# First layer up to its attention: one statistics pass for both norms, query and key parts stored and loaded by chunk, late chunks between the maxima

## What was changed

One pass of statistics over x gives both norms of layer 0: the second one's scale and shift are worked out from the same variance (two square roots, one with the squared epsilon), by batch, so that x is loaded in two halves and the rows that the products need come straight from x. The rows of the first norm, which are read only behind the attention, are made on GpSimd between the maxima of halves 2 and 3. The eight query and key products are taken in the order of QK_ITEMS: three early ones (query chunk 0, key chunks 0 and 1) are split by ScalarE and VectorE, and each is stored and loaded as it comes; the other five are copied out raw by ScalarE and split by GpSimd. Four of those five, and two of the four value chunks, run on TensorE between the first units of maxima. A group's query rows are loaded by half, 18 loads ahead of its maxima and 24 for the rest (18 and 6 before). The clearing of the DRAM slots for the sorted tokens moves behind the loads of the first three groups. Part of the zeroing of key rows goes from VectorE to ScalarE, and the splat's columns go behind the maxima. The other hunks rename or merge semaphores.

```diff
 UNITS = HG * QT
 TURN_AT = 4
 FOLD_AT = 2
-MX_LOADS, REST_LOADS = 18, 6
+MX_LOADS, REST_LOADS = 18, 24
+QK_ITEMS = ((0, 0), (1, 0), (1, 1), (0, 1), (1, 2), (0, 2), (1, 3), (0, 3))
+QK_BANK = (2, 3, 0, 1, 0, 1, 2, 3)
+EARLY = 3
+LATE = len(QK_ITEMS) - EARLY
+RAWS = 4
...
     Qs, at = carve(0, [P, RING, HG * T], BF16)
     Ks, at = carve(at, [P, RING, HG * T], BF16)
-    empty_rows, _ = carve(at, [P, MTILES, DI])
     probs, at = carve(at, [P, 2, HG, CH])
     Vg, at = carve(at, [P, RING, MT, HG, 32])
-    parts, _ = carve(at, [P, 2, SPLITS, N], BF16)
-    part_rest, _ = carve(at + SPLITS * N, [P, 2, CH])
     Kh, at = carve(at, [P, RING, HG * CH], BF16)
+    parts, at = carve(at, [P, 2, SPLITS, N], BF16)
+    assert at <= ARENA
+    scratch = xnT_red[:].rearrange("p a n -> p (a n)")
+    raws = scratch[:, 0:RAWS * CH].rearrange("p (i c) -> p i c", c=CH)
+    part_rest = scratch[:, RAWS * CH:(RAWS + EARLY) * CH].rearrange("p (i c) -> p i c", c=CH)
+    empty_rows = scratch[:, 0:MTILES * DI].rearrange("p (k d) -> p k d", d=DI)
     Yraw = [zden[:, 0], zden[:, 1], xnT_red[:, 0], xnT_red[:, 1]]
     Vtok = tmp_tok
     Ytok1 = hT.rearrange("p (t d) -> p t d", d=D)
...
         def load(dst, src, s):
             sp.dma_start(dst, src).then_inc(sem(s), 16)
-        load(x_tok[:], a["L0_attn_token_embeddings"].rearrange("b (n p) d -> p (b n) d", p=P), "x_in")
+        x_rows = a["L0_attn_token_embeddings"].rearrange("b (n p) d -> p (b n) d", p=P)
+        load(x_tok[:, 0:MT], x_rows[:, 0:MT], "x_in0")
+        load(wqkv[:], a["L0_ffn_w_qkv"], "qkv_w_in")
+        for name in ("L0_ffn_ln1_w", "L0_ffn_ln1_b"):
+            load(lncol[name][:], a[name].rearrange("(d o) -> d o", o=1), "qkv_w_in")
+        load(x_tok[:, MT:NT], x_rows[:, MT:NT], "x_in1")
         for name, t in sqd.items():
             load(t[:], a[name], "w_in")
-        load(wqkv[:], a["L0_ffn_w_qkv"], "w_in")
         load(gate_w[:], a["L0_ffn_gate_w"], "w_in")
-        for name, t in lncol.items():
-            load(t[:], a[name].rearrange("(d o) -> d o", o=1), "lncol_in")
+        for name in ("L0_ffn_ln2_w", "L0_ffn_ln2_b"):
+            load(lncol[name][:], a[name].rearrange("(d o) -> d o", o=1), "w_in")
         load(splat[:], a["L0_attn_splat_positions"], "splat_in")
         load(splatT[:], a["splat_positions_T"], "splat_in")
         load(splat_ls[:], a["L0_attn_splat_log_scales"].rearrange("(s o) -> s o", o=1), "splat_in")
...
         load(wproj[:], a["L0_ffn_w_proj"], "w_in")
-        sp.wait_ge(sem("numbers_ready"), 1)
+        sp.wait_ge(sem("consts_ready"), CONSTS)
+        load(Ks[MXROW:MXROW + SPLITS].rearrange("r s (k c) -> r (s k) c", c=P),
+             ones_bf[0:SPLITS].unsqueeze(1).broadcast_to([SPLITS, RING * HG * T // P, P]), "ksrows_one")
+        def store_parts(i):
+            w, c = QK_ITEMS[i]
+            for j in range(SPLITS):
+                to = qs_d[j, :, c].rearrange("d h t -> h d t") if w == 0 else \
+                    ks_d.rearrange("h (j d) t -> j h d t", d=DK)[j, :, :, c * CH:(c + 1) * CH]
+                load(to, parts[:, w, j, c * CH:(c + 1) * CH], f"parts_stored{min(i, EARLY + 1)}")
+        def q_rows(G, at, part, copies, q, s_name):
+            b, g = G // NG, G % NG
+            for i in range(copies):
+                load(Qs[at + i * DK:at + (i + 1) * DK, G % RING, q * HG * CH:(q + 1) * HG * CH],
+                     qs_d[part, :, b * QH + q, g * HG:(g + 1) * HG, :].rearrange("d h t -> d (h t)"), s_name)
+        def k_rows(G, to, at, part, count_, lo, n, s_name):
+            b, g = G // NG, G % NG
+            v = ks_d[g * HG:(g + 1) * HG, part * DK:(part + count_) * DK, b * T + lo:b * T + lo + n]
+            load(to.rearrange("r (h t) -> r h t", h=HG)[:, :, at:at + n], v.rearrange("h r t -> r h t"), s_name)
+        q_of_row = ((0, 0, 3), (24, 1, 2), (40, 2, 1))
+        k_of_row = ((0, 3), (24, 2), (40, 1))
+        rest = ((48, 1, 2), (56, 2, 1), (112, 2, 2))
+        def load_mx_q(G, q, s_name):
+            for at in (0, HALF):
+                for r, part, copies in q_of_row:
+                    q_rows(G, at + r, part, copies, q, s_name)
+        def load_low_keys(G):
+            for r, n in k_of_row:
+                k_rows(G, Ks[r:r + n * DK, G % RING], 0, 0, n, 0, CH, f"mx_in{G % RING}")
+        def load_high_keys(G):
+            for r, n in k_of_row:
+                k_rows(G, Kh[HALF + r:HALF + r + n * DK, G % RING], 0, 0, n, CH, CH, f"mx_in{G % RING}")
+        def load_rest(G):
+            for r, n in k_of_row:
+                k_rows(G, Ks[r:r + n * DK, G % RING], CH, 0, n, CH, CH, f"rest_in{G % RING}")
+            for r, q_part, k_part in rest:
+                q_rows(G, r, q_part, 1, 0, f"rest_in{G % RING}")
+                k_rows(G, Ks[r:r + DK, G % RING], 0, k_part, 1, 0, T, f"rest_in{G % RING}")
+            for r, q_part, k_part in rest:
+                q_rows(G, r, q_part, 1, 1, f"rest_in{G % RING}")
+        def load_group(G):
+            load_mx_q(G, 0, f"mx_in{G % RING}")
+            load_low_keys(G)
+            load_high_keys(G)
+            load_mx_q(G, 1, f"rest_in{G % RING}")
+            load_rest(G)
+        sp.wait_ge(sem("early_parts"), 1)
+        store_parts(0)
+        sp.wait_ge(sem("early_parts"), 2)
+        store_parts(1)
+        sp.wait_ge(sem("parts_stored0"), SPLITS * 16)
+        load_mx_q(0, 0, "mx_in0")
+        sp.wait_ge(sem("early_parts"), 3)
+        store_parts(2)
+        sp.wait_ge(sem("parts_stored1"), SPLITS * 16)
+        load_low_keys(0)
+        sp.wait_ge(sem("parts_stored2"), SPLITS * 16)
+        load_high_keys(0)
+        sp.wait_ge(sem("late_parts"), 1)
+        store_parts(3)
+        sp.wait_ge(sem("parts_stored3"), SPLITS * 16)
+        load_mx_q(0, 1, "rest_in0")
+        sp.wait_ge(sem("ksrows_zero"), 2)
+        load_rest(0)
+        for G in range(1, RING):
+            load_group(G)
+        sp.wait_ge(sem("empty_ready"), 1)
         for tag in FIRST_TILE:
             load(xs_d[tag].rearrange("(k p) d -> p k d", p=P), empty_rows, "slots_cleared")
-        sp.wait_ge(sem("consts_ready"), 1)
-        load(Ks[MXROW:MXROW + SPLITS].rearrange("r s (k c) -> r (s k) c", c=P),
-             ones_bf[0:SPLITS].unsqueeze(1).broadcast_to([SPLITS, RING * HG * T // P, P]), "ksrows_one")
-        for c in range(NCH):
-            sp.wait_ge(sem("parts_ready"), c + 1)
-            for i in range(SPLITS):
-                load(qs_d[i, :, c].rearrange("d h t -> h d t"), parts[:, 0, i, c * CH:(c + 1) * CH], "q_parts_stored")
...
-        sp.wait_ge(sem("q_parts_stored"), NCH * SPLITS * 16)
-        load_mx_q(0)
-        sp.wait_ge(sem("parts_ready"), 2 * NCH)
-        for j in range(SPLITS):
-            load(ks_d.rearrange("h (j d) t -> j h d t", d=DK)[j], parts[:, 1, j, :], "k_parts_stored")
-        sp.wait_ge(sem("k_parts_stored"), SPLITS * 16)
-        sp.wait_ge(sem("ksrows_zero"), 1)
-        load_mx_k(0)
-        load_rest(0)
-        for G in range(1, RING):
-            load_mx_q(G)
-            load_mx_k(G)
-            load_rest(G)
         for G in range(RING, GROUPS):
             sp.wait_ge(sem("scores_done"), (G - RING + 1) * STEPS * 2)
-            load_mx_q(G)
-            load_mx_k(G)
-            load_rest(G)
+            if G == RING:
+                for i in range(1, LATE):
+                    sp.wait_ge(sem("late_parts"), i + 1)
+                    store_parts(EARLY + i)
+            if G == NG:
+                sp.wait_ge(sem("parts_stored4"), (LATE - 1) * SPLITS * 16)
+            load_group(G)
...
             if G >= RING:
                 pool.wait_ge(sem("pv_done"), (G - RING + 1) * STEPS)
+            if G == NG:
+                pool.wait_ge(sem("v_taken"), NCH)
             b, g = G // NG, G % NG
             src = Vtok[:, bass.ds(b * MT, MT), bass.ds(g * HG * DK, HG * DK)]
             pool.tensor_copy(Vg[:, slot, :, :, 0:DK], src.rearrange("p m (h d) -> p m h d", d=DK)) \
                 .then_inc(sem("vg_ready"), 1)
-        pool.wait_ge(sem("v_tok_ready"), 1)
+        def late_parts(i):
+            w, c = QK_ITEMS[EARLY + i]
+            raw, cs = raws[:, i % RAWS], slice(c * CH, (c + 1) * CH)
+            pool.wait_ge(sem("raw_taken"), i + 1)
+            chain(pool.tensor_tensor(raw, raw, parts[:, w, 0, cs], ALU.subtract), st)
+            chain(pool.tensor_copy(parts[:, w, 1, cs], raw), st)
+            pool.tensor_tensor(parts[:, w, 2, cs], raw, parts[:, w, 1, cs], ALU.subtract) \
+                .then_inc(sem("late_parts"), 1)
+        def first_norm(b):
+            for t in range(MT):
+                last = pool.tensor_scalar(xn_tok[:, b * MT + t, :], x_tok[:, b * MT + t, :], lnb[:, b, 0, t:t + 1],
+                                          lnb[:, b, 6, t:t + 1], ALU.add, ALU.mult)
+                if t % 4 == 3:
+                    last.then_inc(sem("xn_ready"), 1)
+        late_parts(0)
+        pool.wait_ge(sem("v_taken"), QH)
         for G in range(RING):
             values(G, G)
```

(280 more changed lines are left out.)

87 lines of the change are left out of this document (27 added, 60 removed).

## The program it belongs to

```python
xn = _layernorm(x, axis=-1)
x = x + _L0_attn_ref(xn, ...) + _L0_ffn_ref(xn, ...)
...
def _msa(x, w_qkv, w_proj):
    b, n, d = x.shape
    qkv = (x @ w_qkv).reshape(b, n, 3, H, DK)
    q = qkv[:, :, 0].transpose(0, 2, 1, 3)
    k = qkv[:, :, 1].transpose(0, 2, 1, 3)
    v = qkv[:, :, 2].transpose(0, 2, 1, 3)
    attn = jnp.einsum('bhnd,bhmd->bhnm', q, k) * (1.0 / np.sqrt(DK))
    attn = jax.nn.softmax(attn, axis=-1)
    y = jnp.einsum('bhnm,bhmd->bhnd', attn, v)
    y = y.transpose(0, 2, 1, 3).reshape(b, n, d)
    return y @ w_proj
...
x = x + _msa(_layernorm(x, ln1_w, ln1_b), w_qkv, w_proj)
x = x + _moe_mlp(_layernorm(x, ln2_w, ln2_b), gate_w, gate_b, w1, w2)
```

## The kernel as it stood

| | us |
|---|---|
| median of 3 runs (1079.23 to 1086.17) | 1080.26 |
| profiled execution, its own time | 1087.41 |
| its span | 1085.7 |
| TensorE busy (84%) | 916.9 |
| VectorE busy (74%) | 808.2 |
| ScalarE busy (57%) | 617.8 |
| GpSimd busy (38%) | 414.4 |

### Its profile

One profiled execution on the slowest core, in us unless ns is written; L12 is line 12 of the kernel. 1 busy time (PEld: TensorE's weight loads), 2 busy tenths in 40 slices (PEclk: granted clock), 3 DMA queues, 4 the chain that ended last, 5 costly groups with the idle time before them and its releaser, 6 DMA issues.

```text
span 1085.7 us, 21937 instructions
## 1 busy us (share of the span) xinstructions
PE 916.9 (84%) x8068; PEld 463.8 (43%) x8069; DVE 808.2 (74%) x1651; ACT 617.8 (57%) x947; POOL 414.4 (38%) x648
## 2 busy tenths in 40 slices
PE   1414899999999999978792979999999999997994
PEld 1200222222222222456791545555555555554983
DVE  6419799999999996242565259889998999986355
ACT  3400577777777778644122556656666666654843
POOL 2000000100000002305352048998788787786232
PEclk9755799999999999976796889999999999998997
DMA  2965012303203000410126201110000000000113
GB/s 62 178 135 109 11 22 46 62 11 62 54 15 67 1 2 2 128 29 32 54 61 196 75 28 31 36 38 27 26 27 26 24 27 23 27 21 16 38 49 96
DMA packets 66666, 53.55 MB, mean 49 GB/s; under 512 B 8436, under 2 KB 58068, under 8 KB 66565
## 3 DMA queue, kind: packets, MB, share of 16 engines
q1 hardware_dynamic: 63493, 46.73, 19.2%
q0 software_dynamic: 3072, 5.48, 1.6%
HBM read 38.21 MB, written 13.69 MB: 48 GB/s over the span
## 4 chain that ended last, share of the span: by engine, by line
PE 68%; DVE 11%; POOL 7%; issue 4%; ACT 4%; DMA 3%; SPq 2%; DVEq 0%; ACTq 0%; POOLq 0%
PE ps L986 11%; PE ps L972 10%; PE ps L939 8%; PE ps L1243 8%; PE ps L1206 7%; PE ps L1107 4%; PE ps L1117 4%; PE ps L1219 3%; PE ps L1194 3%; POOL m_tokens_sorted L532 2%; DVE mx_halves L1377 2%; PE ps L1227 2%; SPq L346 2%; PE ps L1177 1%; DVE stats L1293 1%
## 5 line engine op out<-in xcount | busy, mean ns | idle before, releaser
L1377 DVE TENSOR_REDUCE mx_halves<-ps 128x1 f32<-128x512 f32 x512 | 330.0, 686 | 43.3 <-PE ps L939 37.6
L744 ACT ACTIVATE arena<-ps 128x1024 f32<-128x1024 f32 x256 | 248.1, 1021 | 147.4 <-PE ps L972 147.2
L1554 DVE TENSOR_REDUCE key_max<-ps 128x64 f32<-128x1024 f32 x128 | 156.6, 1223 | 37.5 <-PE ps L1206 32.6
L939 PE MATMUL ps<-arena 48*128 48x512 bf16 x512 | 106.1, 411 | 60.8 <-DMA arena<-k_parts 36.7
L1206 PE MATMUL ps<-arena 64*128 64x256 f32 x1024 | 134.1, 382 | 5.6 <-ACT arena L848 4.6
L856 ACT ACTIVATE arena<-ps 128x1024 f32<-128x1024 f32 x128 | 131.0, 1024 | 12.3 <-PE ps L1227 10.5
L986 PE MATMUL ps<-arena 128*32 128x512 f32 x1024 | 137.2, 608 | 0.6 <-ACT arena L744 0.6
L972 PE MATMUL ps<-arena 123*128 123x512 bf16 x512 | 135.6, 386 | 2.0 <-DMA arena<-max_rows 1.7
L865 ACT ACTIVATE xnT_and_red<-ps 128x256 f32<-128x256 f32 x128 | 49.1, 383 | 131.0 <-DVE xnT_and_red L1583 127.1
L567 POOL CAST max_parts<-neg_max 128x16 bf16<-128x16 f32 x16 | 3.1, 192 | 301.9 <-DVE neg_max L1366 301.9
L939 PEld LDWEIGHTS ps<-arena 48*128 48x128 bf16 x512 | 24.8, 93 | 216.3 <-DVE mx_halves L1377 175.0
(11 more groups left out here) (251 smaller groups left out, 1292.8 us busy)
## 6 DMA issues: line engine op xcount, KB each, us to landing
arena<-v_padded SPq DMA_DIRECT2D x128, 64.0 KB
arena<-q_parts SPq DMA_DIRECT2D x120, 64.0 KB
arena<-in_L_ffn_w SPq DMA_DIRECT2D x2, 2048.0 KB, 8.8
arena<-in_L_ffn_w SPq DMA_DIRECT2D x16, 256.0 KB, 6.5
m_tokens_sorted<-arena SPq DMA_DIRECT2D x2, 1548.0 KB, 16.7
arena<-m_tokens_sorted SPq DMA_DIRECT2D x48, 64.5 KB, 1.8
arena<-k_parts SPq DMA_DIRECT2D x40, 64.0 KB
q_parts<-arena SPq DMA_DIRECT2D x12, 128.0 KB, 2.6
```

Source lines behind the costliest of these rows:

```text
L744: act.activation(probs[:, k % 2, 2 * pair:2 * pair + 2, :], ps[:, 2 * pair:2 * pair + 2, :], ACT.Exp, scale=SCALE) \
L939: pe.matmul(ps[:, MX + (r + half) % MXN, :], Qs[side, slot, (qh * HG + h) * CH + q * P:(qh * HG + h) * CH + (q + 1) * P], keys[side, slot, ...
L1377: dve.tensor_reduce(mxh[:, X % 2, i % 2, i // 2:i // 2 + 1], ps[:, MX + r % MXN, :], AX, ALU.max, negate=True).then_inc(sem("ring_taken"), 1)
L1554: dve.tensor_reduce(cmax[:, n % 2].rearrange("p (g s) -> p g s", s=TB), ps[:, t:t + 2, :].rearrange("p a (g s j) -> p (a g) s j", s=TB, j= ...
```

## On the chip

Change in run time: -2.9%.

| | before | changed |
|---|---|---|
| median, us | 1083.22 (1079.23 to 1086.3, 4 runs) | 1051.32 (1050.81 to 1052.59, 4 runs) |
| profiled execution, its own time, us | 1087.41 | 1052.59 |
| its span, us | 1085.7 | 1050.8 |

The ratio is 0.9706, 95% interval 0.9678 to 0.9734: faster.

What follows compares the result with a forecast made beforehand. The prediction took everything ahead of the first score product (112.87 us) as adding to the end, with TensorE busy behind it. Sum: 1080.3 - 41 for the earlier first maximum + 3 for stalls = 1042 us, range 1030 to 1056 us.

Steps and rivals of the forecast that it cites:

- The first maximum near 34 us: Start of the kernel: the first maximum was to start near 34 us, 41 us earlier than at 75.16 us.
- the walk: Start, step by step: first early store at 17 to 18 us, third store landing near 30 us, then the high keys' loads.
- their 3 to 5 us: Start: the high keys' loads were to come 3 to 5 us after the third store's landing near 30 us.
- About 10 us for the norms: Ahead of the products: one norm on half the tokens instead of two whole ones, about 10 us less.
- about 10 us for the five products fewer ahead of the first store: Ahead of the first store: three products split rather than eight, about 10 us less.
- The clearing of the slots: During the scores: with 42 smaller loads a group it might delay maximum rows, some 3 us per later half, ending about 1085 us.
- the 8.60 us transfer of maximum rows: Ahead of the first score: the 16 units of maxima and the 8.60 us transfer of their rows behind them were to stay.
- 2 to 4 us in stalls: Five late products, two value chunks and 42 loads a group instead of 24 might cost 2 to 4 us.
- stays as it is: Behind the first score product, TensorE is busy for 99.02 of 100 us, and this was to remain unchanged.
- The base: The time of the kernel before from which the forecast took its saving: 1080.3 us in the sum.

## Looking back

### Why the prediction was right, and where its sum was off

The forecast was 1042 us, range 1030 to 1056; the changed kernel took 1051.32. Direction and mechanism held: the stretch ahead of the first score product is on the path, and shortening it shortens the end.

The main cause of the gain, shown: the start ahead of the first score is 39.55 us shorter, since statistics by batch stand where two norms over all tokens stood, three products are split ahead of the first loads rather than eight, and the slots are no longer cleared ahead of the first stores. The first maximum (the first product that VectorE's maxima need) starts at 34.04 us where it started at 75.16, the attention ends 39.34 us earlier, and the kernel's span is 34.9 us shorter. Put back, the parts of the old start cost at the first maximum:

| put back | first maximum, us | cost, us |
|---|---|---|
| two norms over all tokens, with their own statistics | 34.04 to 45.90 | 11.86 |
| all eight products split and stored ahead of the first load | 34.04 to 48.13 | 14.09 |
| with that, key parts stored by whole tensors | 48.13 to 50.80 | 2.67 |
| with the norms back, slots cleared ahead of the stores | 45.90 to 57.54 | 11.64 |

They add up to 40.26 of the 41.12 us. They were not all put back at once, so that they simply add was not shown. The cost of the norms holds 1.62 us of waiting for the second half of x, and the clearing's was measured with the first parts ready 0.71 us sooner, so the sum comes so near partly by luck.

Step by step:

- The first maximum near 34 us: it came at 34.04. It was found by walking forward through the new order, each transfer and issue with the time that its like took before. The first store came later than in the walk (18.97 us, not 17 to 18) and the key loads took the low end of their 3 to 5 us (3.36 us from the last store's landing to the first maximum), so the last few tenths are luck.
- About 10 us for the norms and about 10 us for the five products fewer ahead of the first store: 11.86 and 14.09 us, the latter with the stores' own issues. Both mechanisms right, both sizes low.
- The clearing of the slots: the forecast had it only as a risk, since it now runs during the scores. Its place in front of the first stores cost 11.64 us when it was put back there, which the forecast named nowhere; the forward walk had it implicitly. The risk did not come: the stretch from the first score to the attention's end is 339.84 us, and was 339.63.
- That the 8.60 us transfer of maximum rows stays behind the first units: wrong, and worth little. It landed in 5.1 us, ahead of the end of the 26 units that TensorE's queue holds in front of the first score; before, TensorE had idled 1.67 us for it. What held the score was TensorE's queue: with the late products between the first units, 39.28 us from first maximum to first score against 37.71 before.
- "2 to 4 us in stalls": right in size. The late products were to go where TensorE idles; it idled 10.14 us ahead of the first maximum, but they stood behind it. With them moved ahead of the first maximum, the first score came 2.9 us earlier than in a kernel with the changed start on the same chip (68.93 against 71.83 us), and 36.00 us after the first maximum instead of 39.28.
- What is behind the first score "stays as it is": this failed, and is the part of the miss that belongs to the kernel. Behind the attention, 3.6 us were given back. A wait for weights that had long been there was put in front of the norm's square root. By the trace the 1.28 us table load then waits for the variances and stands behind VectorE's statistics, where it had run beside them; that the square root took over the wait for the weights is read from the program's order and not shown. TensorE idled 8.21 us where it had idled 6.88, and the gate products ran 6.99 us at a granted clock of 0.50 where they took 5.02 at 0.72. With that wait alone moved away, the stretch from the attention's end to the first scatter took 45.2 us, as before the change (45.1), where the changed kernel took 48.7. Of the 3.5 us the late load is 1.4. The clock's part is not fixed: of seven traces with the load that late, six took 48.4 to 48.8 us, and one, with all eight products split ahead, 46.5, its gate products at 0.65.
- The base: a saving read off a trace whose own run took 1087.41 us was taken off a median of 1080.26. The kernel before takes 1079 to 1090 us from run to run, for reasons that stayed open. The two differ by 7.15 us, by this arithmetic most of the 9.3 us of the miss; whether the change saves the same in a run of before that takes 1080 us was not shown. In the profiled pair the difference is 34.8 us (1087.41 and 1052.59) where 38 was forecast. With the changed kernel timed again beside seven runs of before it was 35.4 us (1084.51 and 1049.15).

### What to carry to other kernels

Where a start is a row of whole-tensor steps, list what the first consumer needs, order the products, splits, stores and loads by that, and walk forward through the new order: that walk gave 34 us for a first maximum measured at 34.04. Look at the whole of the issuing queue, also at transfers that nobody waits for soon: two clearings in front of the first stores cost as much (11.64 us) as the norms did (11.86). A wait added ahead of an activation can move the table load behind a later wait, so look at the table loads after every such edit; and take a saving off the time of the run that it was read from.

### What the runs showed of the hardware

- A small transfer's issue can hold the queue behind large ones: the issue of one of 72 KB took 9.31 us behind two of 1548 KB before the change, and 7.33 us with the clearing put back; alone ahead of the stores, in the changed kernel, it took 0.96 us.
- A few idle microseconds of TensorE can cost more than themselves, and not the same each time. After 6.86 and 6.88 us of idling ahead of the norm's transposes the 32 gate products were granted 0.80 and 0.72 of full speed and took 4.56 and 5.02 us. After 8.21 or 8.22 us they were granted 0.50 throughout in six traces and took 6.99 or 7.00 us, but in a seventh they were granted 0.65 and took 5.53 us; so the length of the idling does not settle the clock by itself.
- Where the table load came behind the wait for the variances, the square root started only after its 1.28 us, 0.01 us behind its end (431.09 to 432.38 us).
- A transfer of 12 KB of maximum rows landed in 5.1 and 3.5 us in two traces of the changed kernel, in 8.6 us before and in 8.80 us with all products split ahead, but in 4.5 us with the same order and whole key stores; what made the difference was not tried.
